# Attention over supporting rows: values formed transposed in two column halves, reciprocals transposed in place of the output, projection copies on ScalarE

## The chip, the core and the metric

The kernel runs on one core of a Trainium2 chip. The core has TensorE (matmuls; it writes to PSUM only), VectorE, ScalarE, GpSimd and queues for DMAs. Each engine works through its own list of instructions in order, and the engines wait for each other by semaphores. The metric is the device time of one execution of the whole program in microseconds; lower is better.

## The reference

A decoder of four layers over x of 32 x 128 x 128; each layer has self attention, attention to a context, and a feed-forward part. The change is in the context attention of the last layer. There, each of the 128 positions attends to the first five context rows that its mask allows, with 8 heads of 64:

```python
am_t = jnp.transpose(attention_mask, (0, 2, 1))
idxs = jnp.where(am_t != 0, jnp.arange(Vv), Vv)
padded = -jax.lax.top_k(-idxs, num_support)[0]          # num_support = 5
vg = vision_pad[jnp.arange(Bb)[:, None, None], padded]
valid = padded != Vv
xn = layer_norm(x, ln_w, ln_b)
q = jnp.einsum('btc,ce->bte', xn, Wq) * SCALE
k, v = jnp.split(jnp.einsum('btkc,ce->btke', vg, Wkv), 2, axis=-1)
...
sim = sim + jnp.where(valid, 0.0, -10000.0)[:, :, None, :]
attn = jax.nn.softmax(sim, axis=-1) * valid
out = jnp.einsum('bthk,btkhd->bthd', attn, vh).reshape(Bb, Tt, INNER)
return jnp.einsum('bte,ec->btc', out, Wout)
```

The result is added to x. The quantised feed-forward part follows and ends the program.

## The kernel before

x stays in SBUF. The stage `support_attention` computes full attention over the 128 context rows and rules out, by a bias in the scores, all but the five wanted. It goes over eight groups of four batches. A batch is two units of work (`U` = 8 units a group): an even unit for heads 0, 2, 4, 6 and an odd one for heads 1, 3, 5, 7, so that unit u belongs to batch u // 2.

TensorE, per batch: `scores` puts the bias of both units into two PSUM banks (L2279) and adds the heads' products by halves of the rows (L2284). Per unit: `transposes` (L2294) turns the four heads' probabilities, VectorE copies them to SBUF (`copy_out`, L2439), and `values` (L2307) multiplies them with the values of the heads: the transposed probabilities of a head are the stationary operand, 128 columns, the head's 64 value columns stream. When both units are done, VectorE multiplies by the reciprocals of the sums (`divided`, L2451), `output_transposes` (L2317) turn the result, ScalarE copies it (L2372), `output` (L2323) multiplies it with the output weights, and VectorE adds that to x (`add_output`, L2457). Transposed output and final product use one PSUM bank, M_BANK, in turn.

Between the scores of one batch, VectorE takes each unit's maximum (L2427, L2430) and ScalarE four exponentials per unit from the score bank (L2380); the next scores wait for both units' exponentials.

The `front` of the next group is spread over the units of the current one: in unit 0 VectorE makes the mask operand and the normalised rows (L2398, L367); in unit 1 TensorE transposes the rows and counts the mask's order (L374, L2249); in units 2 to 7 it makes two of the twelve projections each (keys L2260, queries L2262, values L2264), alternately into the two banks F_BANK. ScalarE copies the even ones to SBUF (L2361), VectorE the odd ones (L2419, L2421). A projection waits until the one before it in its bank was copied.

All is written out by hand: `units` of each engine says what a unit does in which order, and with which lag behind the scores. On TensorE that is front, scores, transposes of the unit before, values of two units before, output transposes five units behind, output six units behind. Loops go over pairs of groups; the first and the last group stand apart, since the first has nothing behind it and the last no front.

The names in the profile are those of the code; L3x stands for this stage. A line of TensorE with x8 for four matmuls is one in two passes.

Of the kernel before, what the change touches and what calls it, by code (L numbers as in the profile page):

```python
# [17 lines left out]
ALU = mybir.AluOpType  # L18
# [4 lines left out]
G = 4  # L23
# [2146 lines left out]
def support_attention(p, name):  # L2170
# [13 lines left out]
     r_steps, sum_ready, o_ready, oT_psum, oT_ready, y_psum, x_part) = p.plan(  # L2184
# [3 lines left out]
        t_psum=U, pt_ready=U, av_psum=G, reciprocal_steps=G, masked_sum_steps=G, o_ready=G, oT_psum=G, oT_ready=G,  # L2188
# [3 lines left out]
    with ExitStack() as ctx:  # L2192
# [10 lines left out]
        o, oT = t("o", [128, 2, HEADS * HD3]), t("oT", [128, CH * S])  # L2203
# [13 lines left out]
        AFTER = 6  # L2217
# [5 lines left out]
        with nc.Block(no_gpsimd_drain=True) as block:  # L2223
# [12 lines left out]
            def _(pe):  # L2236
# [60 lines left out]
                def values(g, a, u, first):  # L2297
                    b, r = u // 2, u % 2
                    pe.wait_ge(*pt_ready.at(g, u + 1))
                    if u == 0:  # L2300
# [8 lines left out]
                    if r == 1:  # L2309
                        last.then_inc(av_psum.sem, 1)  # L2310

                def output_transposes(g, b, first):
                    pe.wait_ge(*o_ready.at(g, b + 1))
# [13 lines left out]
                def units(g, a, steps, first, last):  # L2327
# [3 lines left out]
                    for u in range(steps or AFTER):  # L2331
                        if not last:
                            front(g + 1, 1 - a, u, False)
                        if steps and u % 2 == 0:
                            scores(g, a, u, first)
                        if (steps or u < 1) and not (first and u < 1):
                            h, _, hu = before(g, a, u, 1, U)
                            transposes(h, hu, first)
                        if (steps or u < 2) and not (first and u < 2):
                            h, ha, hu = before(g, a, u, 2, U)  # L2340
                            values(h, ha, hu, first)
                        if u % 2 == 1 and not (first and u < 5) and (steps or u < 5):
                            h, _, hu = before(g, a, u, 5, U)
                            output_transposes(h, hu // 2, first)
                        if u % 2 == 0 and not (first and u < 6):
                            h, _, hu = before(g, a, u, 6, U)
# [4 lines left out]
            def _(act):  # L2351

                def front(g, a, u):
# [4 lines left out]
                    if u >= 2:  # L2358
                        n = 2 * (u - 2)
                        act.wait_ge(*projected.at(g, n + 1))  # L2360
                        nc.scalar.activation(place(a, n), F_BANK[0][:], ACT.Copy, scale=HD3 ** -0.5 if n // CH == 1 else 1.0)\  # L2361
                            .then_inc(even_ready.sem, 1)

                def units(g, a, steps, first, last):
# [3 lines left out]
                    for u in range(steps or AFTER):  # L2368
                        if u % 2 == 0 and not (first and u < 6):
                            h, _, hu = before(g, a, u, 6, U)  # L2370
                            act.wait_ge(*oT_psum.at(h, hu // 2 + 1))
                            nc.scalar.activation(oT[:], M_BANK[:], ACT.Copy).then_inc(oT_ready.sem, 1)  # L2372
# [18 lines left out]
            def _(dve):  # L2391
                v = nc.vector

                def front(g, a, u):
# [20 lines left out]
                    if u >= 2:  # L2415
                        n = 2 * (u - 2) + 1
# [398 lines left out]
```

## Time and profile before

| | |
|---|---|
| three runs, median (lowest to highest) | 2969.79 us (2969.58 to 2980.52) |
| profiled execution | 2977.75 us, span 2975.9 us, mean granted clock 0.907 |
| busy in the span: TensorE matmuls, weight loads | 2357.1 us (79%), 1565.0 us (53%) |
| VectorE, ScalarE, GpSimd | 2137.5 us (72%), 1521.7 us (51%), 990.6 us (33%) |
| this stage | from about 2512 to 2843 us of the span |

The shares are means over twelve stages with different limits, so the changed stage has to be read by itself. Matmul times overlap: one matmul lasts some 270 ns from its start to its modelled end, though the next begins long before. The starts of the weight loads show better at what pace TensorE goes on. "[0.96 <-ACT ...]" at the end of a row is time in which that engine stood idle before the row, and what ended it; "issue" means that the profile shows no wait.

### The profile page before, as it was taken

Reading aid. Unit: us, or ns where it says so; the run is one execution under the profiler, and the core shown is the slowest. Engines: PE = TensorE matmul, PEld = TensorE weight load, DVE = VectorE, ACT = ScalarE, POOL = GpSimd, SP = SyncE. Lnnn points to the kernel's source line nnn. Section 1 sums busy time; section 2 is a strip of 40 time slices with the busy share of each in tenths; the row PEclk is TensorE's granted clock in tenths of the full one; section 3 lists DMA queues with packets and bytes.
Section 4 is the critical chain, followed back from the end, with each engine's and each line's share of the span. In section 5 each row is a group of like instructions: output and inputs, shape, how many; then the busy total and the mean of one; then the engine's idle time right before and its main releaser. Section 6 shows DMA issues by size and latency. Waiting matters only on the chain. (4 is left out here: it accounts for less than half of the span.)

```text
span 2975.9 us, 59505 instructions
## 1 busy us (share of the span) xinstructions
PE 2357.1 (79%) x16940; PEld 1565.0 (53%) x16940; DVE 2137.5 (72%) x6556; ACT 1521.7 (51%) x6525; POOL 990.6 (33%) x1122
## 2 busy tenths in 40 slices
PE   5999789989998964377418879998668887889845
PEld 3666455657775653266404435665335554566634
DVE  6787799988886768323437668877878886566678
ACT  4777566653333431133209977774037775444456
POOL 4444544520000003755566655442025552000000
PEclk9999899999998965599859989999789999999966
DMA  6300100000000010499610000000000000000000
GB/s 209 145 1 1 31 14 22 22 1 1 1 0 1 0 57 25 148 363 348 211 37 2 1 15 16 15 15 1 0 1 2 1 1 9 14 15 14 7 8 21
DMA packets 93060, 133.68 MB, mean 45 GB/s; under 512 B 15568, under 2 KB 51984, under 8 KB 92560
## 3 DMA queue, kind: packets, MB, share of 16 engines
q1 hardware_dynamic: 75408, 97.46, 9.7%
q0 software_dynamic: 8192, 16.79, 1.8%
q10 hardware_dynamic: 9216, 16.78, 1.5%
q8 instruction: 79, 1.29, 0.2%
q14 instruction: 165, 1.35, 0.1%
HBM read 86.94 MB, written 44.04 MB: 44 GB/s over the span
## 5 line engine op out<-in xcount | busy, mean ns | idle before, releaser
L734 ACT ACTIVATE L0x_probs<-bank,L0x_nmax 128x128 f32<-128x128 f32 x512 | 180.9, 369 | 115.5 <-DVE L0x_nmax L775 115.4
L734 ACT ACTIVATE L3a_probs<-L3a_scored,L3a_nmax 128x128 f32<-128x128 f32 x512 | 198.9, 390 | 77.6 <-POOL L3a_nmax L559 75.2
L734 ACT ACTIVATE L0a_probs<-bank,L0a_nmax 128x128 f32<-128x128 f32 x512 | 180.8, 371 | 76.0 <-DVE L0a_nmax L781 72.2
L734 ACT ACTIVATE L2x_probs<-bank,L2x_nmax 128x128 f32<-128x128 f32 x512 | 180.8, 370 | 75.1 <-DVE L2x_nmax L781 72.9
L2073 ACT ACTIVATE L2a_probs<-bank,L2a_nmax 128x128 f32<-128x128 f32 x512 | 179.7, 420 | 25.3 <-DVE L2a_nmax L2116 19.8
L577 POOL TENSOR_TENSOR L0x_kmask<-L0x_kT,L0x_scaled_mask 128x512 f32<-128x512 f32 x128 | 130.3, 1041 | 148.1 <-DVE L0x_kT L825 110.8
L577 POOL TENSOR_TENSOR L0a_kmask<-L0a_kT,L0a_scaled_mask 128x512 f32<-128x512 f32 x128 | 129.3, 1040 | 132.2 <-DVE L0a_kT L827 100.1
L2380 ACT ACTIVATE L3x_probs<-bank,L3x_nmax 128x128 f32<-128x128 f32 x256 | 90.4, 365 | 155.9 <-DVE L3x_nmax L2430 155.8
L577 POOL TENSOR_TENSOR L2x_kmask<-L2x_kT,L2x_scaled_mask 128x512 f32<-128x512 f32 x128 | 129.3, 1039 | 116.3 <-DVE L2x_kT L825 99.7
L1331 POOL DMA_INDIRECT L1f_got<-slot_y,L1f_rows x128 | 122.1, 954 | 102.0 <-DMA slot_y<-L1f_y 61.3
L1535 DVE COPY L1f_y<-bank 128x512 f32<-128x512 f32 x64 | 43.8, 689 | 155.1 <-PE bank L1402 150.9
L1990 POOL TENSOR_TENSOR L2a_vmask<-L2a_v,L2a_temperature 128x512 f32<-128x512 f32 x128 | 130.8, 1044 | 71.9 <-PE bank L2007 65.0
L605 PE MATMUL bank<-L3a_kmask,L3a_qT 128*128 128x512 f32 x256 | 137.9, 621 | 18.5 <-POOL L3a_kmask L577 17.9
L1321 POOL DMA_INDIRECT slot_x<-L1f_xn_all,L1f_rows x128 | 123.4, 964 | 78.4 <-DVE L1f_rows L1528 39.7
L1042 PEld LDWEIGHTS bank<-w_L_ffn_W,L0f_h 128*128 128x128 f32 x1024 | 124.1, 192 | 29.6 <-issue 29.6
L1079 ACT ACTIVATE L0f_relu<-bank 128x512 f32<-128x512 f32 x128 | 75.6, 597 | 120.9 <-PE bank L1033 119.6
L577 POOL TENSOR_TENSOR L3a_kmask<-L3a_kT,L3a_scaled_mask 128x512 f32<-128x512 f32 x128 | 133.0, 1040 | 8.6 <-DVE L3a_kT L827 8.5
L605 PE MATMUL bank<-L2x_kmask,L2x_qT 128*128 128x512 f32 x256 | 132.3, 599 | 0.0
L605 PE MATMUL bank<-L0x_kmask,L0x_qT 128*128 128x512 f32 x256 | 132.2, 599 | 0.0
L2073 ACT ACTIVATION_READ_ACCUMULATOR L2a_probs<-bank,L2a_nmax 128x1 f32 x512 | 132.1, 260 | 0.0
L605 PE MATMUL bank<-L0a_kmask,L0a_qT 128*128 128x512 f32 x256 | 131.2, 594 | 0.0
L781 DVE TENSOR_REDUCE L0a_nmax<-bank 128x4 f32<-128x512 f32 x128 | 88.0, 687 | 57.0 <-PE bank L605 56.4
(674 smaller groups left out, 6873.4 us busy)
## 6 DMA issues: line engine op xcount, KB each, us to landing
L1f_w_in<-L_ffn_kv SPq DMA_DIRECT2D x256, 128.0 KB
slot_x<-zeros SPq DMA_DIRECT2D x64, 256.0 KB, 3.4
L1f_x_in<-slot_x SPq DMA_DIRECT2D x64, 256.0 KB
slot_y<-L1f_y ACTq DMA_DIRECT2D x64, 256.0 KB, 5.5
x_res<-x SPq DMA_DIRECT2D x4, 512.0 KB, 5.7
w_L_ffn_W<-L_ffn_W SPq DMA_DIRECT2D x2, 1024.0 KB, 6.0
L0x_ctxT<-ctx_T SPq DMA_DIRECT2D x8, 256.0 KB, 3.1
L0x_mask_q<-mask_qk SPq DMA_DIRECT2D x8, 256.0 KB, 3.3
```

Source lines behind the costliest of these rows:

```text
L577: nc.gpsimd.tensor_tensor(kmask[:, b % 2, j].rearrange("p (c k) -> p c k", c=PER), kT[:, a, batch(b)].unsqueeze(1).to_broadcast([128, PER, ...
L605: mm(S_BANK[j][:], lhsT=qT[:, a, batch(b)], rhs=kmask[:, b % 2, j], start=not masked, stop=True).then_inc(s_psum.sem, 1)
L734: done = nc.scalar.activation(probs[:, u % 4, batch(c)], src[:, batch(c)], ACT.Exp, bias=nmax[:, b, h:h + 1], accum_out=rsum[:, b, h:h + 1])
L781: v.tensor_reduce(nmax[:, b, heads], src, axis=AX, op=ALU.max, negate=True).then_inc(max_ready.sem, 1)
L1042: last = mm(Y_BANK[e % 2][:, batch(b)], lhsT=h[:, (2 * e + half) % 8, batch(b)], rhs=w2[:, e, half, :], start=(half == 0), stop=(half == 1))
L1079: nc.scalar.activation(relu[:, n % 4, :], H_BANK[n % 4][:], ACT.Relu).then_inc(relu_ready.sem, 1)
L1321: nc.gpsimd.indirect_dma_start(xs[h][:, :], bass.IndirectOffsetOnAxis(ap=rows[:, b * K + i:b * K + i + 1].bitcast(U32), axis=0), xn[:, bat ...
L1331: nc.gpsimd.indirect_dma_start(got[:, b % G_RING, i, :], None, ys[h][:, :], bass.IndirectOffsetOnAxis(ap=rows[:, b * K + i:b * K + i + 1]. ...
L1535: v.tensor_copy(y[:, n % Y_RING, :], Y_BANK[n % 2][:]).then_inc(y_ready.sem, 1)
L1990: nc.gpsimd.tensor_tensor(vmask[:, b % 2, j].rearrange("p (c k) -> p c k", c=PER), vv[:, a, batch(b)].unsqueeze(1).to_broadcast([128, PER, ...
L2073: done = nc.scalar.activation(probs[:, b % 2, j, batch(c)], S_BANK[j][:, batch(c)], ACT.Exp, bias=nmax[:, b, h:h + 1], accum_out=rsum[:, b ...
L2380: done = nc.scalar.activation(probs[:, u % 4, batch(ch)], S_BANK[r][:, batch(ch)], ACT.Exp, bias=nmax[:, b, i:i + 1], accum_out=rsum[:, b, ...
```

## The change

The values of a head are formed transposed: its 64 value columns are now the stationary operand, the transposed probabilities stream, and the two units of a batch use the two column halves of the array, `tile_position=(0, 64 * r)`, so that the result stands transposed in one bank. `values` is called once a batch, after the copies of both units. The output needs no transposing; instead VectorE repeats each reciprocal over 64 columns (`rrep`, in `reciprocals`), `divisors` transpose that, ScalarE copies it (`rT`), and `divided` multiplies the two 128 x 512 operands into `oT`. ScalarE now copies all twelve projections, and VectorE none. The orders are new: scores stand before the front, both maxima of a batch follow each other, transposes lag by two units, divisors and values by four, division and output by five, the addition by six.

```diff
-                def values(g, a, u, first):
-                    b, r = u // 2, u % 2
-                    pe.wait_ge(*pt_ready.at(g, u + 1))
...
-                    if r == 0 and not (first and b == 0):
-                        pe.wait_ge(*o_ready.at(g, b))
+                def values(g, a, b, first):
+                    pe.wait_ge(*pt_ready.at(g, 2 * b + 2))
...
+                    if not (first and b == 0):
+                        pe.wait_ge(*oT_ready.at(g, b))
                     for ch in range(CH):
-                        h = 2 * ch + r
-                        last = mm(O_BANK[:, h * HD3:(h + 1) * HD3], lhsT=probsT[:, u % 4, batch(ch)],
-                                  rhs=vv[:, a, b, h * HD3:(h + 1) * HD3], start=True, stop=True)
...
+                        for r in range(2):
+                            h = 2 * ch + r
+                            last = mm(O_BANK[64 * r:64 * r + 64, batch(ch)], lhsT=vv[:, a, b, h * HD3:(h + 1) * HD3],
+                                      rhs=probsT[:, (2 * b + r) % 4, batch(ch)], start=True, stop=True,
+                                      tile_position=(0, 64 * r), skip_group_check=True)
+                    last.then_inc(av_psum.sem, 1)
+
+                def divisors(g, b, first):
+                    pe.wait_ge(*rrep_ready.at(g, b + 1))
                     if not (first and b == 0):
                         pe.wait_ge(*x_part.at(g, b))
                     for ch in range(CH):
-                        last = nc.tensor.transpose(M_BANK[:, batch(ch)], o[:, b % 2, batch(ch)], p.ident[:])
-                    last.then_inc(oT_psum.sem, 1)
+                        last = nc.tensor.transpose(M_BANK[:, batch(ch)], rrep[:, b % 2, batch(ch)], p.ident[:])
+                    last.then_inc(rT_psum.sem, 1)
...
-                    if u >= 2:
-                        n = 2 * (u - 2)
+                    for n in (2 * (u - 2), 2 * (u - 2) + 1) if u >= 2 else ():
                         act.wait_ge(*projected.at(g, n + 1))
...
+                        if u % 2 == 1 and not (first and u < 5) and (steps or u < 5):
+                            h, _, hu = before(g, a, u, 5, U)
+                            act.wait_ge(*rT_psum.at(h, hu // 2 + 1))
+                            if not (first and u == 5):
+                                act.wait_ge(*oT_ready.at(h, hu // 2))
+                            nc.scalar.activation(rT[:], M_BANK[:], ACT.Copy).then_inc(rT_ready.sem, 1)
...
+                    v.tensor_copy(rrep[:, b % 2, :].rearrange("p (c r d) -> p c r d", c=CH, r=2),
+                                  rrec[:, b, :].rearrange("p (r c) -> p c r", r=2).unsqueeze(3).to_broadcast([128, CH, 2, HD3]))\
+                        .then_inc(rrep_ready.sem, 1)
 
                 def divided(g, b):
-                    dve.wait_ge(*r_steps.at(g, b + 1))
+                    dve.wait_ge(*rT_ready.at(g, b + 1))
                     dve.wait_ge(*av_psum.at(g, b + 1))
...
+                    v.tensor_tensor(oT[:], O_BANK[:], rT[:], ALU.mult).then_inc(oT_ready.sem, 1)
```

On TensorE, the last batch of the first group before, with the value projections of the next group (L2264), read from the bias of its scores on:

```order
L2279 MATMUL bank<-L3x_score_bias,ident_bf 128x512 x2
L2284 MATMUL bank<-L3x_kT,L3x_qT 128x128 x8
L2294 MATMUL bank<-ident,L3x_probs 128x128 x4
L2307 MATMUL bank<-L3x_v,L3x_probsT 128x64 x4
L2323 MATMUL bank<-w_L_xattn_Wout,L3x_oT 128x128 x4
L2264 MATMUL bank<-w_L_xattn_Wkv,L3x_ctxT 128x512 x2
L2294 MATMUL bank<-ident,L3x_probs 128x128 x4
L2307 MATMUL bank<-L3x_v,L3x_probsT 128x64 x4
L2317 MATMUL bank<-ident,L3x_o 128x128 x4
```

The same batch in the changed kernel (its divisors are L3x_rrep):

```order
L2279 MATMUL bank<-L3x_score_bias,ident_bf 128x512 x2
L2284 MATMUL bank<-L3x_kT,L3x_qT 128x128 x8
L2264 MATMUL bank<-w_L_xattn_Wkv,L3x_ctxT 128x512 x2
L2294 MATMUL bank<-ident,L3x_probs 128x128 x4
L2317 MATMUL bank<-ident,L3x_rrep 128x128 x4
L2307 MATMUL bank<-L3x_probsT,L3x_v 64x128 x8
L2264 MATMUL bank<-w_L_xattn_Wkv,L3x_ctxT 128x512 x2
L2294 MATMUL bank<-ident,L3x_probs 128x128 x4
L2323 MATMUL bank<-w_L_xattn_Wout,L3x_oT 128x128 x4
```

A projection pair now stands between the scores and the next transposes, the transposes for the division come ahead of the values, and the values of both units stand together.

On VectorE, the same batch before, with the numbers of the PSUM banks (0 and 1 scores, 2 and 3 transposed probabilities, 5 a projection, 6 values, 7 M_BANK):

```order
L2451 TENSOR_TENSOR L3x_o<-bank6,L3x_rrec 128x512
L2427 TENSOR_REDUCE L3x_rowmax<-bank0 128x4
L2430 TENSOR_SCALAR L3x_nmax<-L3x_rowmax,L3x_nfloor 128x4
L2421 COPY L3x_v<-bank5 128x512
L2439 COPY L3x_probsT<-bank3 128x512
L2457 TENSOR_TENSOR x_res<-x_res,bank7 128x128
L2427 TENSOR_REDUCE L3x_rowmax<-bank1 128x4
L2430 TENSOR_SCALAR L3x_nmax<-L3x_rowmax,L3x_nfloor 128x4
L2433 TENSOR_SCALAR L3x_eshift<-L3x_nmax 128x8
L2421 COPY L3x_v<-bank5 128x512
L2439 COPY L3x_probsT<-bank2 128x512
```

And in the changed kernel, where maxima are L2419 and L2422, the addition is L2453 and the division L2449:

```order
L2419 TENSOR_REDUCE L3x_rowmax<-bank0 128x4
L2422 TENSOR_SCALAR L3x_nmax<-L3x_rowmax,L3x_nfloor 128x4
L2419 TENSOR_REDUCE L3x_rowmax<-bank1 128x4
L2422 TENSOR_SCALAR L3x_nmax<-L3x_rowmax,L3x_nfloor 128x4
L2425 TENSOR_SCALAR L3x_eshift<-L3x_nmax 128x8
L2453 TENSOR_TENSOR x_res<-x_res,bank7 128x128
L2431 COPY L3x_probsT<-bank2 128x512
L2449 TENSOR_TENSOR L3x_oT<-bank6,L3x_rT 128x512
L2431 COPY L3x_probsT<-bank3 128x512
L2435 SCALAR_TENSOR_TENSOR L3x_rsum<-L3x_e,L3x_pads,L3x_rsum 128x8
L2438 RECIPROCAL L3x_rrec<-L3x_rsum 128x8
L2442 COPY L3x_rrep<-L3x_rrec 128x512
```

The addition to x stands behind both maxima now, the projection copies are gone, and the repeat of the reciprocals ends the batch.

## Rows read from the trace of the kernel before

**Rows 1.** busy time by stretch, the first and the six middle groups

```profile
core 0: us, PE busy (x) PEld busy (x) DVE busy (x) ACT busy (x) POOL busy (x), PEclk, DMA share, GB/s
2527.69:2569.00 41.31, 31.76 (x198) 20.62 (x197) 22.25 (x53) 16.60 (x76) 0.00 (x0) 0.92 0.05 15
2569.00:2804.89 235.89, 213.29 (x1491) 153.12 (x1489) 152.71 (x385) 109.59 (x474) 0.00 (x0) 1.00 0.04 13
```

**Rows 2.** TensorE weight loads in order of time: start us, us, engine, line, operation

```profile
2707.51 0.10 PEld L2279 LDWEIGHTS bank<-L3x_score_bias,ident_bf 128*128 128x128 bf16 x1 [0.33 <-issue]
...
2709.12 0.42 PEld L2294 LDWEIGHTS bank<-ident,L3x_probs 128*128 128x128 f32 x4
2709.51 0.97 PEld L2307 LDWEIGHTS bank<-L3x_v,L3x_probsT 128*128 128x128 f32 x8
2710.40 0.97 PEld L2323 LDWEIGHTS bank<-w_L_xattn_Wout,L3x_oT 128*128 128x128 f32 x8
2712.34 0.30 PEld L2262 LDWEIGHTS bank<-L3x_xnT,w_L_xattn_Wq 128*128 128x128 f32 x2 [0.96 <-ACT L3x_qT L2361]
...
2713.73 0.14 PEld L2294 LDWEIGHTS bank<-ident,L3x_probs 128*128 128x128 f32 x1 [0.24 <-issue]
...
2714.49 0.97 PEld L2307 LDWEIGHTS bank<-L3x_v,L3x_probsT 128*128 128x128 f32 x8
2715.33 0.48 PEld L2317 LDWEIGHTS bank<-ident,L3x_o 128*128 128x128 f32 x4
2716.12 0.30 PEld L2264 LDWEIGHTS bank<-w_L_xattn_Wkv,L3x_ctxT 128*128 128x128 f32 x2 [0.32 <-ACT L3x_qT L2361]
...
2717.95 0.10 PEld L2279 LDWEIGHTS bank<-L3x_score_bias,ident_bf 128*128 128x128 bf16 x1 [0.33 <-issue]
```

**Rows 3.** TensorE in order of time, first scores of groups 1 and 7

```profile
2568.95 0.60 PE L2279 MATMUL bank<-L3x_score_bias,ident_bf 128*128 128x512 bf16 x2
...
2804.89 0.60 PE L2279 MATMUL bank<-L3x_score_bias,ident_bf 128*128 128x512 bf16 x2
```

**Rows 4.** TensorE weight loads in an earlier attention stage, 32-column quarters

```profile
454.93 0.81 PEld L630 LDWEIGHTS bank<-L0x_probsT,L0x_vpad 128*32 128x32 f32 x32
...
455.94 0.42 PEld L668 LDWEIGHTS bank<-ident,L0x_rrep 128*128 128x128 f32 x4 [0.20 <-issue]
```

**Rows 5.** VectorE and ScalarE in order of time, beside the batch of rows 2

```profile
2709.23 0.69 DVE L2427 TENSOR_REDUCE L3x_rowmax<-bank 128x4 f32<-128x512 f32 x1 [2.83 <-PE bank L2284]
...
2709.95 0.23 DVE L2430 TENSOR_SCALAR L3x_nmax<-L3x_rowmax,L3x_nfloor 128x4 f32<-128x4 f32 x1
...
2710.30 0.37 ACT L2380 ACTIVATE L3x_probs<-bank,L3x_nmax 128x128 f32<-128x128 f32 x1 [4.05 <-DVE L3x_nmax L2430]
...
2711.68 0.60 ACT L2361 ACTIVATE L3x_qT<-bank 128x512 f32<-128x512 f32 x1
2711.71 0.29 DVE L2457 TENSOR_TENSOR x_res<-x_res,bank 128x128 f32 x1 [0.34 <-PE bank L2323]
```

**Rows 6.** groups by line and shape, this stage: xcount, busy us, mean ns

```profile
L2398 DVE TENSOR_SCALAR L3x_named<-L3x_mask 128x512 bf16<-128x512 int32 x8 | 3.4, 420 | 5.5 <-DMA L3x_mask<-visible 5.5
...
L2439 DVE COPY L3x_probsT<-bank 128x512 f32<-128x512 f32 x64 | 43.7, 682 | 0.4 <-PE bank L2294 0.4
...
L2307 PEld LDWEIGHTS bank<-L3x_v,L3x_probsT 128*128 128x128 f32 x512 | 62.2, 192 | 0.0
```

**Rows 7.** first batch of a group in order of time, next rows prepared

```profile
2729.50 0.42 DVE L2398 TENSOR_SCALAR L3x_named<-L3x_mask 128x512 bf16<-128x512 int32 x1
...
2729.83 1.11 DVE L367 TENSOR_SCALAR L3x_xn<-x_res,ln_scale,ln_shift 128x128 f32 x4
...
2731.33 0.42 PEld L2294 LDWEIGHTS bank<-ident,L3x_probs 128*128 128x128 f32 x4
```

**Rows 8.** last scores and last statistics of the stage in order of time

```profile
2826.34 0.61 PE L2279 MATMUL bank<-L3x_score_bias,ident_bf 128*128 128x512 bf16 x2 [1.53 <-ACT L3x_probs L2380]
...
2842.10 0.87 DVE L382 BATCH_NORM_STATS2 row_stats<-x_res 128x6 f32<-128x128 f32 x4
```

More of the change, by code:

```diff
@@ L2216, in support_attention @@
         prep.base += 3
-        AFTER = 6
+        AFTER = 8
         def place(a, n):
@@ L2331, in units @@
                     for u in range(steps or AFTER):
+                        if steps and u % 2 == 0:
+                            scores(g, a, u, first)
                         if not last:
                             front(g + 1, 1 - a, u, False)
[L2334 to L2337, printed above, removed]
+                        if (steps or u < 2) and not (first and u < 2):
+                            h, _, hu = before(g, a, u, 2, U)
                             transposes(h, hu, first)
-                        if (steps or u < 2) and not (first and u < 2):
-                            h, ha, hu = before(g, a, u, 2, U)
-                            values(h, ha, hu, first)
+                        if u % 2 == 0 and not (first and u < 4) and (steps or u < 4):
+                            h, ha, hu = before(g, a, u, 4, U)
+                            divisors(h, hu // 2, first)
+                            values(h, ha, hu // 2, first)
                         if u % 2 == 1 and not (first and u < 5) and (steps or u < 5):
                             h, _, hu = before(g, a, u, 5, U)
-                            output_transposes(h, hu // 2, first)
-                        if u % 2 == 0 and not (first and u < 6):
-                            h, _, hu = before(g, a, u, 6, U)
                             output(h, hu // 2)
@@ L2439, in copy_out, with reciprocals @@
                     v.tensor_copy(probsT[:, u % 4, :], T_BANK[u % 2][:]).then_inc(pt_ready.sem, 1)
-                def reciprocals(g, a, b):
+                def reciprocals(g, a, b, first):
                     dve.wait_ge(*e_ready.at(g, b + 1))
@@ L2465, in units @@
                     for u in range(steps or AFTER):
-                        if u % 2 == 0 and not (first and u < 4) and (steps or u < 4):
-                            h, _, hu = before(g, a, u, 4, U)
+                        if u % 2 == 1 and not (first and u < 5) and (steps or u < 5):
+                            h, _, hu = before(g, a, u, 5, U)
                             divided(h, hu // 2)
-                        if u % 2 == 1 and not (first and u < 7):
-                            h, _, hu = before(g, a, u, 7, U)
+                        if steps and u % 2 == 0:
+                            maxima(g, a, u)
+                            maxima(g, a, u + 1)
+                        if u % 2 == 0 and not (first and u < 6) and (steps or u < 6):
+                            h, _, hu = before(g, a, u, 6, U)
                             add_output(h, hu // 2)
-                        if steps:
-                            maxima(g, a, u)
                         if not last and u:
                             front(g + 1, 1 - a, u)
-                        if (steps or u < 1) and not (first and u < 1):
-                            h, _, hu = before(g, a, u, 1, U)
+                        if (steps or u < 2) and not (first and u < 2):
+                            h, _, hu = before(g, a, u, 2, U)
                             copy_out(h, hu, first)
@@ L2480, in units @@
                             h, ha, hu = before(g, a, u, 3, U)
-                            reciprocals(h, ha, hu // 2)
+                            reciprocals(h, ha, hu // 2, first)
                         if not last and u == 0:
```

33 lines of the change are left out of this document (9 added, 24 removed).

## The prediction

> **What bounds the kernel now.** The stage that is changed runs from about 2512 to 2843 us of the span, eight groups of four batches. I read it in this order: the busy time by stretch, then TensorE's weight loads through one batch, then VectorE and ScalarE beside them, then a row of each kind for prices.
>
> In the six middle groups TensorE is busy 213 of 236 us at a granted clock of 1.00 (2.4 GHz), VectorE 153, ScalarE 110, and GpSimd nothing [rows 1]: TensorE's order decides. Its weight loads show the pace. One batch, from score bias to score bias, takes 10.44 us: scores 1.61, transposes 0.39, values 0.89, output 0.98, a wait of 0.96 for ScalarE's copy of a projection, a projection pair with its transposes 2.15, values 0.84, output transposes 0.48 with 0.31 of wait, and a projection pair 1.83 [rows 2]. So 9.2 us are work and 1.27 are waits on ScalarE. The first batch of a group is shorter, and a group takes (2804.89 - 2568.95)/6 = 39.3 us [rows 3].
>
> **The change on TensorE.** The values: before, 16 passes a batch (8 heads, each matmul in two passes), each with a 128x128 load and a stream of 64 columns, 0.89 + 0.84 = 1.73 us. After, 16 passes with loads of 64 columns into one half of the array and streams of 128 columns. This form is not in the trace. The nearest row is another stage's, of the same kind with quarters: 32 passes of 128x32 load in 0.81 us, and 0.20 more before the next load, 1.01 in all [rows 4]. A quarter pass there costs 25 ns and a full one here 0.111 (eight in 0.89), so four quarters ran beside each other; two halves should too, and 16 of them are as much as 32 quarters. I take 1.0 us. The ends: 0.81 with nothing lost at the switch, and 1.73 where the halves take turns, as dear as full passes.
>
> The 0.20 us without a load behind the quarters is what "TensorEngine Tiling (Array Packing)" of the Trainium skill, section Key Properties, says of it: a change of the tiling mode drains TensorE. By that rule there would be one such switch in and one out for a batch; the trace agrees with the one out, and shows its price.
>
> The four transposes of the divided output become four transposes of the repeated reciprocals: same count, same shape, 0.48 us. Projections, scores, transposes of probabilities and output keep their counts. Work in a full batch after: scores 1.61 and 0.10 for the first bias load, two projection pairs with transposes 2 x 2.15, divisors 0.48, values 1.0, output 0.98: 8.47 us.
>
> **The waits after.** Count from the second bias load, t = 0. VectorE starts the first maximum at 1.72; a maximum with its minimum takes 0.95, and both now stand back to back, so with the 0.17 shift it is free at 3.8; then it adds the last output, 0.29, which frees the bank that the divisors go to, at 4.1 [rows 5]. TensorE comes to the divisors at 1.61 + 2.15 = 3.8 and waits 0.35: a new wait in every batch. The exponentials run from 2.79 to 4.17 (1.38 for four) [rows 5]. ScalarE's two projection copies follow, 0.60 each, done at 4.8 and 5.4; the next projections come at 4.1 + 0.48 + 1.0 = 5.6, so the old waits of 0.96 and 0.31 go. The copy of the transposed divisors ends at 6.0, the second exponentials at 7.4, and scores need them at 8.8: 1.4 to spare. VectorE divides at 6.1 to 6.8, the output wants it at 7.8. Nothing of ScalarE's six extra copies (3.6 us a group) is on the path as long as these spares hold; without them each late copy delays a projection one for one.
>
> On VectorE six copies of 0.68 leave a group and four repeats come. A repeat is SBUF to SBUF, 512 wide: 0.42 us by the mask row of that kind, 0.68 by the copy out of PSUM at most [rows 6]; I take 0.42. It ends at about 9.5 and the next maximum is at 10.5, so either is hidden, in the tail alone it is on the path.
>
> So a full batch takes 8.47 + 0.35 = 8.8 us. The first batch of a group has no projections, but TensorE waits there for the normalised rows of the next group. VectorE is free at 4.1, copies (0.68), and from its mask step to TensorE's next transposes is 1.83 [rows 7]: 6.6. The values end at 5.6, inside that. Then transposes 0.42, output 0.98, and 0.1 for the bias load: 8.1. A group: 8.1 + 3 x 8.8 = 34.5, against 39.3: 4.8 us x 6 groups = 29 us.
>
> **The ends.** The first group takes 41.3 us at a mean clock of 0.92 [rows 1, 3]: its second batch starts with projections that wait for a copy, and there the clock falls. After, its scores come first. Two of its batches have no divisors and values yet, and stay on the score loop of 6.8 us (below): 6.1 + 6.9 + 8.5 + 8.8 = 30.3, and 1.8 as an estimate for half-clock work that I expect to stay: 32, a gain of 9, between 6 and 11.
>
> The last group has no projections and is bound by the loop scores, maximum, exponentials, scores. Before, three batches take 2826.34 - 2804.89 = 21.45 [rows 3, 8]. After, the divisors' copy stands between the two exponentials: 4.1 + 0.48 + 0.05 to start it, 0.60, 1.38 and hops: 6.8 a batch, 20.4; a gain of 1. The tail, from the last scores to the end of the statistics (2842.10 + 0.87), is 16.6 [rows 8]. After: exponentials to 6.7, transposes 0.42, copy 0.68, sums, reciprocal and repeat 0.95, divisors 0.48, values 1.0, division 0.69, output 1.1, addition 0.29, statistics 0.87 with hops: 13.3; a gain of 3.
>
> Sum: 29 + 9 + 1 + 3 = 42 us. The profiled execution took 2977.75 (span 2975.9), so 2936 for one like it; the median of the runs is 2969.79, 8 us lower, and I take the same 42 from it: 2928.
>
> **Rivals.** *The halves take turns* (values 1.73): full batch 9.5, first batch still 8.1 as its values hide behind the rows' wait, group 36.7, 2.6 x 6 = 16, first group 7.7, end 3.6: 27 us, 2943. For it: no row shows halves of columns; against it: quarters.
>
> *ScalarE's queue becomes the wait.* It gets all twelve copies, and each stands behind four exponentials that wait for VectorE. If they run 2.1 us later than reckoned, the 0.8 of spare is gone and 1.3 us of wait are back in each full batch: 10.1, group 38.4, 0.9 x 6 = 5.5, first group 6, end 4: 15 us, 2954. For it: ScalarE stands idle before most exponentials, it follows VectorE. Against: its queue has 6.0 us of work in 8.8.
>
> *Loads under column halves are not overlapped at all*: each pass pays its whole load, 192 ns [rows 6], 16 of them 3.07 us. Full batch 10.9; first batch 4.1 + 0.48 + 3.07, then rows, order, transposes and output 2.1: 9.8; group 42.4, slower by 3.1 x 6 = 19; first group a gain of 5, the last slower by 5: 2988 in all. The point from which it decides: each us of values costs about 29 us, so the gain of 42 is gone at 2.45 us, 153 ns a pass. The quarters took 25 [rows 4].
>
> For this last one speaks the same page, section Restrictions and Gotchas: column tiling excludes the fast weight load. By that rule loads would be slower; the trace shows no such price in the quarters' 0.81 us.
>
> **How the numbers follow.** Forecast 0.66; turns 0.13; ScalarE's queue 0.12; loads not overlapped 0.06; no effect for a reason I don't see 0.03. The likeliest alone: 2914 (values 0.81, no wait for the divisors' bank: group 32.5, 41 + 11 + 4) to 2942. The range reaches to the queue's case: 2914 to 2955. A measurement of this kernel tells about 0.5%, 15 us, from no change: faster 0.66 + 0.13 + a third of 0.12 = 0.83; same the rest of 0.12 and 0.03 = 0.11; slower 0.06.
>
> **What will show it.** In the profile after: the values' 16 weight loads in 0.8 to 1.1 us; a full batch of 8.6 to 9.0 from score bias to score bias and a group of 34 to 35.5; no idle time before projections for ScalarE's copies, a new wait of 0.2 to 0.5 before the divisors' transposes for the addition to x; VectorE's repeat at 0.4 to 0.7; the clock at 1.00 from the second group on. It is wrong if projections still wait, if the values' loads take 0.1 us or more each, or if the scores wait for the second exponentials.

## The result, and the profile after

The changed kernel takes 2936.73 us (median of 4 runs, 2930.73 to 2948.26) against 2972.70 us for the kernel before on the same chip (4 runs): 36 us faster by the medians. The ratio estimated from all these runs is 0.9876, 95% interval 0.9855 to 0.9897, which is 37 us. Forecast were 2928 us and a gain of 42, counted from the median of 2969.79 us of the first three runs of the kernel before. The profiled execution took 2948.26 us, span 2946.4. In it the changed stage, from the first transposes of its rows to those of the feed-forward part behind it, takes 2829.71 - 2518.75 = 311.0 us, before 2858.38 - 2513.03 = 345.4: 34.4 less.

Busy time by stretch, as in [rows 1]: first group, six middle groups, the three score loops of the last group, and one first batch out of the middle groups.

```profile
core 0: us, PE busy (x) PEld busy (x) DVE busy (x) ACT busy (x) POOL busy (x), PEclk, DMA share, GB/s
2532.81:2564.65 31.84, 28.69 (x185) 18.18 (x184) 18.02 (x45) 20.28 (x84) 0.00 (x0) 0.89 0.06 17
2564.65:2772.87 208.22, 195.65 (x1490) 131.91 (x1489) 142.26 (x373) 125.31 (x510) 0.00 (x0) 0.99 0.05 16
2772.87:2796.76 23.89, 17.95 (x164) 13.74 (x163) 15.63 (x43) 10.78 (x54) 0.00 (x0) 0.93 0.00 1
2633.54:2642.94 9.40, 7.53 (x65) 6.18 (x64) 7.26 (x21) 4.37 (x19) 0.00 (x0) 0.82 0.17 56
```

The six groups went from 235.9 to 208.2 us. TensorE is busy 17.6 us less in them and idle 10.0 less. This busy time is no count of work: matmuls overlap and their ends are modelled, and in e5 below it falls from 213.3 to 205.5 us with the instructions of before. A steady batch, TensorE's weight loads in order of time, to be laid beside [rows 2]:

```profile
2660.70 0.21 PEld L2279 LDWEIGHTS bank<-L3x_score_bias,ident_bf 128*128 128x128 bf16 x2
2661.33 0.97 PEld L2284 LDWEIGHTS bank<-L3x_kT,L3x_qT 64*128 64x128 f32 x16 [0.42 <-issue]
2662.42 0.30 PEld L2264 LDWEIGHTS bank<-w_L_xattn_Wkv,L3x_ctxT 128*128 128x128 f32 x2
...
2664.93 0.42 PEld L2317 LDWEIGHTS bank<-ident,L3x_rrep 128*128 128x128 f32 x4 [0.32 <-DVE x_res L2453]
2665.51 0.85 PEld L2307 LDWEIGHTS bank<-L3x_probsT,L3x_v 128*64 128x64 f32 x16 [0.17 <-issue]
2666.54 0.30 PEld L2264 LDWEIGHTS bank<-w_L_xattn_Wkv,L3x_ctxT 128*128 128x128 f32 x2 [0.17 <-issue]
...
2668.69 0.97 PEld L2323 LDWEIGHTS bank<-w_L_xattn_Wout,L3x_oT 128*128 128x128 f32 x8
2669.58 0.21 PEld L2279 LDWEIGHTS bank<-L3x_score_bias,ident_bf 128*128 128x128 bf16 x2
```

8.88 us from bias to bias, before 10.44. No projection waits for a copy any more; the one wait left in a full batch is 0.32 us ahead of the divisors, for the addition to x (L2453), which gives back their bank. In the first batch of a group, where no projections stand between scores and divisors, the same wait is 2.1 us:

```profile
2568.90 0.42 PEld L2317 LDWEIGHTS bank<-ident,L3x_rrep 128*128 128x128 f32 x4 [2.11 <-DVE x_res L2453]
```

The sixteen loads of the values take 0.85 us, and on either side of them 0.17 us pass without a load. By groups (count, busy us, mean ns), beside [rows 6]:

```profile
L2307 PEld LDWEIGHTS bank<-L3x_probsT,L3x_v 128*64 128x64 f32 x512 | 27.5, 137 | 5.4 <-issue 4.4 <-DVE L3x_probsT L2431 1.0
...
L2442 DVE COPY L3x_rrep<-L3x_rrec 128x512 f32<-128x512 f32 x32 | 13.7, 427 | 2.4
```

The loads went from 62.2 to 27.5 us. The mean of one (137 ns) is longer than the pace (0.85 / 16 = 53 ns), since loads overlap.

In the last group there are no projections, and the loop got longer: 23.89 us against 21.55. One of its batches, all engines in order of time:

```profile
2772.87 0.21 PEld L2279 LDWEIGHTS bank<-L3x_score_bias,ident_bf 128*128 128x128 bf16 x2
...
2775.56 0.69 DVE L2419 TENSOR_REDUCE L3x_rowmax<-bank 128x4 f32<-128x512 f32 x1
...
2776.63 0.28 DVE L2453 TENSOR_TENSOR x_res<-x_res,bank 128x128 f32<-128x128 f32 x1
...
2777.05 0.63 PE L2317 MATMUL bank<-ident,L3x_rrep 128*128 128x128 f32 x4 [1.80 <-DVE x_res L2453]
...
2778.82 0.69 DVE L2449 TENSOR_TENSOR L3x_oT<-bank,L3x_rT 128x512 f32<-128x512 f32 x1 [1.31 <-PE bank L2307]
...
2779.24 0.38 ACT L2379 ACTIVATE L3x_probs<-bank,L3x_nmax 128x128 f32<-128x128 f32 x1
...
2779.57 1.16 PE L2323 MATMUL bank<-w_L_xattn_Wout,L3x_oT 128*128 128x128 f32 x8 [0.28 <-DVE L3x_oT L2449]
...
2780.45 0.21 PEld L2279 LDWEIGHTS bank<-L3x_score_bias,ident_bf 128*128 128x128 bf16 x2
```

7.58 us in this batch. Read it as a chain: both maxima, then the addition, then divisors and values, then the division, then the output, and behind it in TensorE's queue the next scores. The last exponential (L2379) ends at 2779.62, and the scores start 0.83 us later.

Behind the last scores (2796.87) the last two batches go one after the other. TensorE's divisors of each, and the statistics that end the stage's work on x:

```profile
2805.14 0.42 PEld L2317 LDWEIGHTS bank<-ident,L3x_rrep 128*128 128x128 f32 x4 [0.33 <-DVE L3x_rrep L2442]
...
2809.38 0.42 PEld L2317 LDWEIGHTS bank<-ident,L3x_rrep 128*128 128x128 f32 x4 [0.72 <-DVE L3x_rrep L2442]
...
2813.44 0.87 DVE L382 BATCH_NORM_STATS2 row_stats<-x_res 128x6 f32<-128x128 f32 x4
```

From the last scores to the end of the statistics 17.4 us pass, before 16.6 [rows 8].

### The profile page after: what moved, and what is told of

Read it like the earlier page. It is cut to its first block and busy times, and to the rows that moved or that the text cites. A ratio compares the mean times of both kernels' runs of the same rounds, so it can differ in the third digit from the quotient of the medians.

```text
span 2946.4 us, 59576 instructions
## 1 busy us (share of the span) xinstructions
PE 2336.7 (79%) x16936; PEld 1538.5 (52%) x16940; DVE 2122.1 (72%) x6540; ACT 1543.9 (52%) x6573; POOL 990.2 (34%) x1122
## 5 line engine op out<-in xcount | busy, mean ns | idle before, releaser
L2073 ACT ACTIVATE L2a_probs<-bank,L2a_nmax 128x128 f32<-128x128 f32 x512 | 179.7, 419 | 27.7 <-DVE L2a_nmax L2116 23.8
L2379 ACT ACTIVATE L3x_probs<-bank,L3x_nmax 128x128 f32<-128x128 f32 x256 | 91.2, 383 | 104.5 <-DVE L3x_nmax L2422 104.5
```

The source lines that it names most:

```text
L2073: done = nc.scalar.activation(probs[:, b % 2, j, batch(c)], S_BANK[j][:, batch(c)], ACT.Exp, bias=nmax[:, b, h:h + 1], accum_out=rsum[:, b ...
L2379: done = nc.scalar.activation(probs[:, u % 4, batch(ch)], S_BANK[r][:, batch(ch)], ACT.Exp, bias=nmax[:, b, i:i + 1], accum_out=rsum[:, b, ...
```

## The experiments

The stage of each kernel, read from the weight loads of its trace as above (us; the first group from its score bias, the six middle groups, the three loops of the last group, and from there to the first transposes of the feed-forward part; some 14 to 16 us ahead of the first score bias belong to the stage and have no column). Each kernel was profiled once, so the columns are of one execution:

| kernel | ratio to before, 95% | first | six | last | rest | stage, against before |
|---|---|---|---|---|---|---|
| before | 1 | 41.2 | 235.9 | 21.6 | 32.0 | 345.4 |
| changed | 0.9876 (0.9855 to 0.9897) | 31.8 | 208.2 | 23.9 | 32.9 | -34.4 |
| e1 halves in blocks | 0.9961 (0.9947 to 0.9975) | 32.9 | 226.1 | 26.9 | 35.9 | -9.6 |
| e2 odd copies on VectorE | 0.9913 (0.9899 to 0.9926) | 30.1 | 219.2 | 23.9 | 33.1 | -24.4 |
| e3 addition first | 0.9822 (0.9803 to 0.9840) | 31.5 | 199.9 | 19.7 | 31.8 | -46.8 |
| e4 copies alone | 0.9988 (0.9977 to 0.9999) | 40.1 | 233.6 | 21.6 | 33.6 | -1.0 |
| e5 order alone | 0.9884 (0.9866 to 0.9903) | 31.6 | 211.2 | 18.1 | 31.7 | -38.1 |
| e6 addition and rows early | 0.9838 (0.9820 to 0.9857) | 31.6 | 198.8 | 19.7 | 31.9 | -49.5 |
| e7 changed, old order | 1.0108 (1.0088 to 1.0129) | 41.9 | 264.2 | 23.8 | 32.9 | +33.0 |
| e9 scores first alone | 0.9900 (0.9876 to 0.9924) | 35.6 | 212.5 | 21.6 | 32.0 | -29.2 |
| e10 maxima paired alone | 0.9957 (0.9936 to 0.9977) | 38.2 | 230.0 | 18.1 | 31.7 | -12.7 |

Each ratio is to runs of the kernel before on the same chip. The stage's change accounts for the ratio within 7 us in every row (2975 x 0.0124 = 37 for the changed kernel).

**e1: the halves in blocks.**

```diff
-                    for ch in range(CH):
-                        for r in range(2):
+                    for r in range(2):
+                        for ch in range(CH):
                             h = 2 * ch + r
```

> The changed kernel, with the values of the four heads of one column half issued as a block and then those of the other half, instead of half by half in turn; same sixteen passes. Theory (neighbouring passes overlap because they lie in different halves of the array): eight passes in the same half run one behind the other, each load near the 0.111 us of a full pass of before, so the sixteen loads take 1.5 to 1.8 us instead of 0.85; a full batch goes from 8.88 to 9.5 to 9.8 us, a group from 34.5 to about 36.5, and the kernel takes 15 to 25 us longer than the changed one: ratio to the kernel before 0.993 to 0.996. Rival (a load of 64 columns is cheap by itself, whatever half its neighbour has): sixteen loads stay at 0.8 to 0.95 us and the ratio stays at that of the changed kernel, 0.986 to 0.990.

Weight loads of a full batch, then a stretch of a group's first batch in the busy view (columns as above, clock 0.54), then the values' instructions alone (matmuls, weight loads) in the first 0.49 us of such a block, here and in the changed kernel:

```profile
2613.05 1.34 PEld L2307 LDWEIGHTS bank<-L3x_probsT,L3x_v 128*64 128x64 f32 x16 [0.17 <-issue]
2614.56 0.30 PEld L2262 LDWEIGHTS bank<-L3x_xnT,w_L_xattn_Wq 128*128 128x128 f32 x2 [0.17 <-issue]
```

```profile
2631.17:2634.86 3.69, 3.69 (x20) 3.06 (x20) 1.91 (x6) 2.24 (x12) 0.00 (x0) 0.54 0.00 0
```

```profile
2613.04:2613.53 0.49, 0.48 (x4) 0.49 (x5) 1.00 0.00 0
```

```profile
2665.50:2665.99 0.49, 0.47 (x8) 0.47 (x10) 1.00 0.00 0
```

The loads take 1.34 us instead of 0.85 and a full batch 9.37 instead of 8.88. So the rival falls: the order of the halves matters. The theory's pace holds: at the start of a block of one half five loads begin in 0.49 us, about 0.11 us apart, as full passes do [rows 2], where ten begin with the halves in turn. Its total of 1.5 to 1.8 us was too high, because the second block starts before the first has ended: eight loads 0.11 us apart are some 0.87 us, and both blocks together take 1.34. The whole loss against the changed kernel, 25 us by the ratios, is at the upper edge of the forecast. The other part of it is the clock: five of the six first batches take 9.8 to 9.9 us instead of 7.8, with the clock near 1.2 GHz behind the wait for the addition.

**e2: the odd projection copies back on VectorE**, order and halves kept; the copy stands behind the maxima. First ScalarE, then VectorE:

```diff
-                    for n in (2 * (u - 2), 2 * (u - 2) + 1) if u >= 2 else ():
+                    for n in (2 * (u - 2),) if u >= 2 else ():
...
+                    if u >= 2:
+                        n = 2 * (u - 2) + 1
+                        dve.wait_ge(*projected.at(g, n + 1))
...
```

> The changed kernel, with the odd six projection copies of a group put back on VectorE, behind its second maximum as before; order of the work and column halves stay. Theory (what removed the waits for the copies is the new order, scores ahead of the projections, which puts the copies behind four exponentials in time; the engine is of no weight): TensorE's waits ahead of projections stay under 0.3 us a batch, but the copy stands ahead of VectorE's division, which has about 1 us to spare, so a full batch stays at 8.8 to 9.1 us and the ratio to the kernel before at 0.985 to 0.992. Rival (the copies had to leave VectorE): waits of 0.6 us or more a batch come back ahead of divisors, output or scores, a group takes 36.5 us or more and the ratio is 0.994 or above.

Full batches take 8.89 us and the projections wait for no copy; the time is inside the theory's range. But two first batches take 13.6 us, the others 7.9 to 8.2. There VectorE stood still with no releaser in the profile, some 3 us beyond the end of the scores (TensorE was past them, at the transposes):

```profile
2623.26 0.66 PE L2294 MATMUL bank<-ident,L3x_probs 128*128 128x128 f32 x4
2626.39 0.69 DVE L2426 TENSOR_REDUCE L3x_rowmax<-bank 128x4 f32<-128x512 f32 x1 [3.76 <-issue]
```

Two times 5.5 us are the 11 us by which the six groups of this execution are longer than those of the changed kernel; part of each is the half clock behind the stall. The ratios differ by 11 us too, but that the other executions have the same stalls is not shown. So in full batches the engine of the copies has no price of its own on TensorE's path. The stalls came with this edit alone, and not by the wait that the rival names (last section).

**e3: the addition ahead of the maxima.**

```diff
...
+                        if added:
+                            h, _, hu = before(g, a, u, 6, U)
+                            add_output(h, hu // 2)
                         if steps and u % 2 == 0:
                             maxima(g, a, u)
                             maxima(g, a, u + 1)
...
-                            add_output(h, hu // 2)
+                        if added and hu // 2 == G - 1:
+                            row_statistics(p, dve, h, x_part, G)
```

> The changed kernel, with VectorE's addition of the last output to x put ahead of the two maxima instead of behind them; the row statistics stay behind the maxima. Theory (the divisors' transposes wait only for this addition to give back their bank): the wait of 0.32 us in a full batch, 2.1 in the first of a group and 1.8 in the last group's batches goes; the maxima come 0.3 us later. Full batch 8.88 to 8.5 to 8.7 us, first batch 7.8 to 7.2 to 7.6, last group's batches 7.6 to 6.6 to 7.0: 8 to 14 us off the changed kernel, ratio to the kernel before 0.982 to 0.986. Rival (the wait is put down to the addition, but what ends last is VectorE's maxima and their exponentials, so it moves to the transposes of probabilities or to the scores): the same sum of waits at another place, ratio 0.986 to 0.991.

Weight loads of a batch in the last group:

```profile
2760.50 0.21 PEld L2279 LDWEIGHTS bank<-L3x_score_bias,ident_bf 128*128 128x128 bf16 x2
...
2762.61 0.47 PEld L2317 LDWEIGHTS bank<-ident,L3x_rrep 128*128 128x128 f32 x4
2763.25 0.85 PEld L2307 LDWEIGHTS bank<-L3x_probsT,L3x_v 128*64 128x64 f32 x16 [0.17 <-issue]
...
2766.09 0.97 PEld L2323 LDWEIGHTS bank<-w_L_xattn_Wout,L3x_oT 128*128 128x128 f32 x8 [1.39 <-DVE L3x_oT L2449]
2766.97 0.21 PEld L2279 LDWEIGHTS bank<-L3x_score_bias,ident_bf 128*128 128x128 bf16 x2
```

The divisors no longer wait. Full batch 8.58, first batch 7.6, last group 6.5 to 6.8 a batch: as the theory has it, or a little better, 12.4 us off the stage, and the interval lies apart from that of the changed kernel. Some 2.6 of the 12.4 are two batches in which the clock fell in the changed kernel's execution and not in this one. Two waits come back in part, at other places than the rival names: in the first batch 1.57 us ahead of the next group's rows, where 2.1 stood ahead of the divisors, and in the last group 1.39 us ahead of the output.

**e4: the copies alone**, in the kernel before: all twelve on ScalarE.

```diff
-                    if u >= 2:
-                        n = 2 * (u - 2)
+                    for n in (2 * (u - 2), 2 * (u - 2) + 1) if u >= 2 else ():
                         act.wait_ge(*projected.at(g, n + 1))
...
```

> The kernel before, with one part of the change alone: all twelve projection copies of a group on ScalarE; order and values as before. Theory (in the old order the copies are what projections wait for, so a second copy of 0.6 us behind the first makes TensorE wait longer): the waits of 0.96 and 0.31 us in a full batch become 1.5 to 2.0 in all, a group goes from 39.3 to 40 to 41.5 us, ratio to the kernel before 1.002 to 1.006. Rival (the move gives VectorE room and is of use by itself): 0.994 to 0.999.

Weight loads of a full batch, the two that wait:

```profile
2663.90 0.30 PEld L2262 LDWEIGHTS bank<-L3x_xnT,w_L_xattn_Wq 128*128 128x128 f32 x2 [0.96 <-ACT L3x_qT L2360]
...
2667.73 0.30 PEld L2264 LDWEIGHTS bank<-w_L_xattn_Wkv,L3x_ctxT 128*128 128x128 f32 x2 [0.36 <-ACT L3x_qT L2360]
```

My theory falls: the waits are those of [rows 2] to 0.04 us. A pair waits for the even copy; the odd one ends behind it in time for the second projection, whose load follows as in the kernel before. In the other full batch with two waits the second, 0.32 us, is gone (10.09 us). The ratio lies at the upper end of the rival's range, a gain of 0.2% at most.

**e5: the order alone**, in the kernel before; values, output transposes, odd copies and the lags behind the scores in their old form.

```diff
+                        if steps and u % 2 == 0:
+                            scores(g, a, u, first)
                         if not last:
                             front(g + 1, 1 - a, u, False)
-                        if steps and u % 2 == 0:
-                            scores(g, a, u, first)
...
-                        if steps:
+                        if steps and u % 2 == 0:
                             maxima(g, a, u)
+                            maxima(g, a, u + 1)
```

> The kernel before, with the new order alone: scores ahead of projections on TensorE, both maxima side by side on VectorE; values in the old form (two full passes a head, the output transposed after the division), odd copies on VectorE. Theory (of the 36 us gained most come from the waits of 1.27 us a batch that the order removes, and some 0.7 us a batch from the column halves): full batch 10.44 to 9.3 to 9.7 us, ratio to the kernel before 0.991 to 0.995, so 15 to 25 us faster than before. Rival A (the order needs the copies on ScalarE and the reciprocal ahead of the values; alone it only moves the waits): ratio 0.998 to 1.005. Rival B (the order is everything and the halves nothing): ratio 0.986 to 0.989.

Weight loads of a full batch:

```profile
2667.10 0.21 PEld L2279 LDWEIGHTS bank<-L3x_score_bias,ident_bf 128*128 128x128 bf16 x2
...
2670.97 0.97 PEld L2307 LDWEIGHTS bank<-L3x_v,L3x_probsT 128*128 128x128 f32 x8
...
2674.92 0.97 PEld L2307 LDWEIGHTS bank<-L3x_v,L3x_probsT 128*128 128x128 f32 x8
2675.76 0.48 PEld L2317 LDWEIGHTS bank<-ident,L3x_o 128*128 128x128 f32 x4
2676.20 0.21 PEld L2279 LDWEIGHTS bank<-L3x_score_bias,ident_bf 128*128 128x128 bf16 x2
```

9.10 us, and every wait on ScalarE's copies is gone. The theory underrated the order; rival B holds, and the whole measured gain is there without the halves. The rest of the change (halves, transposed reciprocals, ScalarE's copies, longer lags) takes 0.22 us more off a full batch (8.88), and the last group gives that back (18.1 against 23.9 us).

**e7: the changed kernel in the old order**, the fourth corner; its longer lags stay.

```diff
+                        if not last:
+                            front(g + 1, 1 - a, u, False)
                         if steps and u % 2 == 0:
                             scores(g, a, u, first)
-                        if not last:
-                            front(g + 1, 1 - a, u, False)
...
-                        if steps and u % 2 == 0:
+                        if steps:
                             maxima(g, a, u)
-                            maxima(g, a, u + 1)
```

> The changed kernel with the old order: projections ahead of scores on TensorE, a maximum in each unit instead of two side by side on VectorE; column halves, transposed reciprocals and copies on ScalarE stay. With it the four corners are run: neither, order alone, halves and copies alone, both. Theory (order alone gave the whole gain; the halves shorten work of 0.7 us a batch, but with the projections ahead of the scores TensorE waits for the copies anyway, and longer with two of them on ScalarE): waits of 1.2 to 2.0 us a full batch remain, a full batch takes 9.9 to 10.7 us, a group 38 to 41, ratio 0.993 to 1.006. Rival (the halves are worth their 0.7 us a batch in either order, and what hid them in the new order is the last group alone): full batch 9.5 to 9.8, group 36 to 37, ratio 0.987 to 0.992.

Weight loads of a full batch, those that wait:

```profile
2636.82 0.42 PEld L2317 LDWEIGHTS bank<-ident,L3x_rrep 128*128 128x128 f32 x4 [0.96 <-DVE x_res L2453]
...
2638.66 0.30 PEld L2262 LDWEIGHTS bank<-L3x_xnT,w_L_xattn_Wq 128*128 128x128 f32 x2 [0.40 <-ACT L3x_qT L2358]
...
2643.51 0.30 PEld L2264 LDWEIGHTS bank<-w_L_xattn_Wkv,L3x_ctxT 128*128 128x128 f32 x2 [1.73 <-ACT L3x_qT L2358]
```

Worse than either expectation: 1.08% slower than before, a full batch 11.50 us, 3.1 of it waits (up to 12.4 where the clock fell). The direction is the theory's (copies awaited, and longer); the wait for the divisors' bank, 0.96 us, was not in it. So the parts do not add: halves and copies alone cost 32 us, the order alone brings 34.5, both 37 (ratio x 2975).

**e9 and e10: the order's two lines apart**, each in the kernel before: the first hunk alone (scores first on TensorE), or the second alone (the maxima side by side on VectorE).

```diff
+                        if steps and u % 2 == 0:
+                            scores(g, a, u, first)
                         if not last:
                             front(g + 1, 1 - a, u, False)
-                        if steps and u % 2 == 0:
-                            scores(g, a, u, first)
```

```diff
-                        if steps:
+                        if steps and u % 2 == 0:
                             maxima(g, a, u)
+                            maxima(g, a, u + 1)
```

> The kernel before, with one line of the order alone: scores ahead of projections on TensorE; VectorE's two maxima stay in their two units, values and copies as before. Theory (the copies of the projections stand behind the exponentials on ScalarE, so scores issued earlier let exponentials and copies be done before the next projections come; this line alone gives the gain of the order): full batch 9.1 to 9.3 us, a group 35 to 36, ratio to the kernel before 0.987 to 0.991. Rival (the second maximum comes a unit later, behind the odd copy, so the second exponentials hold up the next even copy, and both lines are needed): full batch 9.6 to 10.2, ratio 0.993 to 1.000.

> The kernel before, with the other line of the order alone: VectorE's two maxima side by side; TensorE still issues projections ahead of scores. Theory (the scores come too late for the exponentials to leave ScalarE free for the copy that the next projections wait for, whatever VectorE does): the waits of 0.96 and 0.31 us a full batch stay within 0.3 us in all, a group 38.5 to 40.5, ratio 0.995 to 1.006. Rival (the exponentials follow the maxima, and pairing them is what frees ScalarE in time): a group 36 to 37.5, ratio 0.988 to 0.994.

Weight loads: of e9 the larger of the two waits that are left in a group, and of e10 the one that stays.

```profile
2583.68 0.11 PEld L2279 LDWEIGHTS bank<-L3x_score_bias,ident_bf 128*128 128x128 bf16 x2 [0.82 <-ACT L3x_probs L2380]
```

```profile
2657.69 0.30 PEld L2262 LDWEIGHTS bank<-L3x_xnT,w_L_xattn_Wq 128*128 128x128 f32 x2 [0.96 <-ACT L3x_qT L2361]
```

Both theories hold in the main. Scores first alone brings 29 of the 38 us of the stage, full batches of 9.0, 9.9 and 9.0 us in a group, since the second exponentials, a unit later, now hold up scores. Pairing alone leaves the 0.96 us wait and takes the other away, though in one batch of a group a wait of 0.72 us for VectorE's odd copy comes instead (10.26 and 10.09 us against 10.44); a group takes 38.3 us, just under the theory's range. It brings 12.7 us, 3.4 of them in the last group.

**e6: besides e3's edit, the next group's rows ahead of VectorE's copy of the probabilities.**

```diff
-                        if not last and u:
+                        if not last:
                             front(g + 1, 1 - a, u)
...
                             copy_out(h, hu, first)
...
-                        if not last and u == 0:
-                            front(g + 1, 1 - a, u)
```

> The changed kernel with the addition ahead of the maxima, as in the run before, and besides VectorE's step with the mask and the normalised rows of the next group ahead of its copy of the transposed probabilities, in the first batch of each group. Theory (TensorE waits 1.57 us for the normalised rows in the first batch of a group): they come 0.69 us earlier, the first batch goes from 7.6 to 6.9 to 7.1 us, a group from 33.3 to about 32.7, 4 to 5 us in all on the stage; ratio to the kernel before 0.978 to 0.983. Rival (the copy of the probabilities is now late, and the values or the second transposes wait for it): first batch 7.5 us or longer, ratio 0.982 to 0.986.

Weight loads of a first batch:

```profile
2593.52 0.91 PEld L374 LDWEIGHTS bank<-ident,L3x_xn 128*128 128x128 f32 x4 [0.93 <-DVE L3x_xn L367]
...
2595.49 0.97 PEld L2323 LDWEIGHTS bank<-w_L_xattn_Wout,L3x_oT 128*128 128x128 f32 x8 [0.44 <-DVE L3x_oT L2449]
```

The wait for the rows falls from 1.57 to 0.93 us, and 0.44 come back ahead of the output, whose division is now late: first batch 7.4, the stage 2.7 us shorter than in e3. The theory's 0.6 a batch was 0.2, and the ratio lies in the rival's range; the times of e3 and e6 are not apart. e3 beats the changed kernel by 2975 x 0.0054 = 16 us, with intervals apart; the interval of e6 just touches that of the changed kernel.

## Why the prediction was right, and where it was not

*The values* came as reckoned from the quarters: 0.85 and 0.17 us, forecast 1.0. The rival of halves in turn and that of loads without overlap are out; e1 shows that the overlap is one of loads in different halves, and that each half by itself keeps the pace of full passes. One sign of being wrong, loads of 0.1 us or more each, has to be read by the pace: a load begins every 53 ns, though one lasts 137. The 0.17 us on the way in was not counted. The Trainium skill, "TensorEngine Tiling (Array Packing)", section Key Properties, has a change of the tiling mode drain TensorE; the two gaps of 0.17 us agree with it. By the Trainium skill, the same page, section Restrictions and Gotchas, column tiling excludes the fast weight load; no run here has such a load beside it, and the loads went from 62.2 to 27.5 us all the same.

*The waits on copies* are gone, by the order alone (e5), as the count from t = 0 had it. ScalarE's queue did not become the wait in any full batch; it was busy 5.5 us of 8.88, where the rival's paragraph says 6.0.

*The new wait* for the divisors' bank was 0.32, forecast 0.35; the full batch 8.88, forecast 8.8; the first batch 7.8, forecast 8.1; five of the six groups 34.4 to 34.5, forecast 34.5. The sixth took 36.0, because the clock, forecast at 1.00 from the second group on, fell in its first batch (0.82 over the batch). The six groups brought 27.7 of 29.

*The first group* took 31.84, forecast 32. In that sum 1.8 us of half-clock work were an estimate that no row gives. The second batch took 8.40 us at a mean clock of 0.72, where the sum has 6.9 and these 1.8; so the estimate came out near, and nothing here shows why.

*The ends are the mis-sized term.* Forecast were gains of 1 us in the loops of the last group and 3 in the tail; measured is a loss of 2.3 in the loops and 0.9 behind them. The step that failed is the same in both: the chain through a batch's own exponentials was followed, and what stands ahead in TensorE's list was left out.

In the loops the chain that was followed came as reckoned: the addition ends at 4.04 us, forecast 4.1, and the last exponential at 6.75, forecast 6.8 for the batch. But the next scores stand in the list behind the output, the output waits for the division, and the division for the values: 7.58 us, and 8.64 in the one batch where the clock fell. In a full batch a projection pair stands between values and output and covers the division; in the last group nothing does. e3 moves the addition and brings the loop to 6.47. In e5 it takes 6.05: there the addition ends 1 us before the output transposes come to the bank, and no copy stands between the exponentials.

In the tail the sum lets the divisors of the last batch follow its own exponentials, at 8.75 us behind the last scores. They came at 12.5, since the batch before has its divisors, values, division, output and addition ahead: 4.2 us from its divisors to those of the last batch. So 17.4 us pass to the end of the statistics, where 13.3 were forecast.

*The sum*: 42 forecast, 34.4 by the stage of one execution, 36 by the medians and 37 by the ratio; the ends account for 7 of the 7.6 us between 42 and 34.4.

What the prediction did not do is split its gain between the parts. It counted 0.73 us a batch for the values as if it came on top. Against e5, which has the order without the halves, a full batch gains 0.22: some 0.17 go by at the switch on the way in, and 0.32 in the divisors' wait. e3 frees the latter (8.58 against 9.10). It is 13 us faster than e5 by the medians on the same chip, 18 by the ratios (0.0062 x 2975), 8.6 in the stage of one execution.

## What to carry to other kernels

Where an engine works through its list in order, issue the start of the long round trip (scores, maxima, exponentials) ahead of work that waits for what comes behind that trip; one such line brought most of the gain here. Follow the engine's whole list in every kind of loop trip, above all in the last ones, where the work that covers a wait has ended and more than one batch is still under way, and ask which instruction gives back the buffer and what stands ahead of it. Where several parts change together, run the corners: one part alone can be a loss and still be of use with the others.

## What was not expected of the hardware

- In one column half a load began about every 0.11 us, as in the full array (0.111); the two halves ran beside each other, ten loads in 0.49 us with the halves in turn against five at the start of a block in one half. The trace doesn't name the half of a load; that the blocks overlap where they meet is read from the total of 1.34 us. On each side of the values 0.17 us go by without a load.
- After TensorE's wait of 2.1 us in a first batch the clock fell to 1.2 GHz for part of the batch once in six groups of the changed kernel, and in five of six of e1, whose waits are the same and whose values behind them are longer. e3, e5 and e6, with waits of 0.9 to 1.6 us there, kept 1.00 over all six groups. What decides it stays open.
- In e2 VectorE stood 3.8 and 3.6 us with nothing to wait for, some 3 of them after the scores had ended. Both stalls open a turn of the loop over pairs of groups, the second and the third. From the scores of group 3 to those of group 7 the instruction queue q14 moved 10 packets in e2, three of them around each stall, and none in any other kernel here; and e2 has the most VectorE instructions in the six groups, 409 against 373 in the changed kernel and 385 before. So it is likely that VectorE's loop was fetched anew in each turn and its instructions came late; that q14 serves VectorE is not shown, and no run was made on it.
